# Two-layer vision tower: norms of tokens, first mixture and attention taken stream by stream, and the padded copy of v moved a phase earlier

**Profile.** One profiled execution on the slowest core, in us unless ns is written; L12 is line 12 of the kernel. 1 busy time (PEld: TensorE's weight loads), 2 busy tenths in 40 slices (PEclk: granted clock), 3 DMA queues, 4 the chain that ended last, 5 costly groups with the idle time before them and its releaser, 6 DMA issues. The chain is left out here.

```text
span 1044.8 us, 20427 instructions
## 1 busy us (share of the span) xinstructions
PE 938.8 (90%) x8471; PEld 837.1 (80%) x8471; DVE 540.0 (52%) x912; ACT 276.9 (27%) x474; POOL 280.8 (27%) x198
## 2 busy tenths in 40 slices
PE   8989896679499999996896886999999999999997
PEld 6856564467389999995784886888999999999997
DVE  1657799256620211101401896256666766776764
ACT  0322230021112111110334773222222232222221
POOL 0026300000135544532000776132222422322320
PEclk9888998568599999998798896989899999999999
DMA  8000000000589999983000001102233233233211
GB/s 293 2 1 0 1 3 4 4 28 1 196 334 322 321 340 315 339 279 70 2 1 1 3 1 61 61 1 100 77 107 123 77 110 119 83 111 112 77 47 47
DMA packets 22790, 108.98 MB, mean 104 GB/s; under 512 B 4645, under 2 KB 12517, under 8 KB 17221
## 3 DMA queue, kind: packets, MB, share of 16 engines
q0 software_dynamic: 8736, 61.35, 17.1%
q1 hardware_dynamic: 13988, 46.69, 13.1%
HBM read 100.50 MB, written 7.52 MB: 103 GB/s over the span
## 5 line engine op out<-in xcount | busy, mean ns | idle before, releaser
L1491 PE MATMUL tail_ps<-hi,wqkv_hi 128*128 128x392 f32 (+1 forms) x408 | 107.8, 346 | 0.0
L1491 PE MATMUL tail_ps<-hi,wqkv_lo 128*128 128x392 f32 (+1 forms) x408 | 107.4, 345 | 0.0
L1491 PE MATMUL tail_ps<-lo,wqkv_hi 128*128 128x392 f32 (+1 forms) x408 | 107.2, 344 | 0.0
L1153 PE MATMUL moe_ps<-moe_xt,moe_wt_area 128*128 128x128 f32 x832 | 98.8, 278 | 0.0
L1153 PEld LDWEIGHTS moe_ps<-moe_xt,moe_wt_area 128*128 128x128 f32 x832 | 96.7, 195 | 0.1
L1242 DVE TENSOR_SCALAR moe_yb<-moe_ps,row_gates 128x256 f32<-128x256 f32 x26 | 12.6, 484 | 160.7 <-PE moe_ps L1165 160.7
L1165 PE MATMUL moe_ps<-moe_wt_area,moe_hid 128*128 128x256 f32 x416 | 93.9, 380 | 0.0
L1625 DVE TENSOR_TENSOR tail_hlo<-tail_oT,tail_hhi 128x784 fp32r<-128x784 f32 (+1 forms) x51 | 66.9, 1311 | 47.6 <-ACT tail_hhi L1563 47.6
L1414 POOL CAST wqkv_hi<-raw 128x1536 fp32r<-128x1536 f32 x17 | 27.1, 1594 | 226.6 <-PE tail_ps L1504 226.6
L1165 PEld LDWEIGHTS moe_ps<-moe_wt_area,moe_hid 128*128 128x128 f32 x416 | 77.3, 191 | 9.3
L1563 ACT ACTIVATE tail_hhi<-tail_oT 128x784 fp32r<-128x784 f32 (+1 forms) x51 | 44.1, 865 | 131.6 <-DVE tail_oT L1637 126.3
(11 more groups left out here) (329 smaller groups left out, 1684.1 us busy)
## 6 DMA issues: line engine op xcount, KB each, us to landing
raw<-in_moe SPq DMA_DIRECT2D x17, 768.0 KB, 4.2
tail_stream_area<-gate_rows SPq DMA_DIRECT2D x8, 1184.0 KB, 5.6
y<-gate_rows SPq DMA_DIRECT2D x8, 1184.0 KB, 5.7
x_rows<-raw SPq DMA_DIRECT2D x5, 256.0 KB, 2.2
moe_wt_area<-sums SPq DMA_DIRECT2D x5, 256.0 KB, 4.0
raw<-in_wqkv SPq DMA_DIRECT2D x1, 1024.0 KB, 5.3
r<-in_patches SPq DMA_DIRECT2D x2, 432.0 KB, 4.5
k<-in_patches SPq DMA_DIRECT2D x1, 864.0 KB, 5.9
```

The source lines that it names most:

```text
L1153: last = pe.matmul(pu[b % 2][j // 4][:, j % 4, :], up_at(wt[b % WB], k, j), xt[b % 2][:, k, :], start=(k == 0), stop=(k == KH - 1))
L1491: last = pe.matmul(pu[j][:, 0:w], up_at(wt[b], k, j), xt[:, k, at], start=(n == 0), stop=(n == 5))
```

**Timings so far.**

- median of 3 runs: 1048.92 us (1043.19 to 1050.86)
- time of the profiled execution: 1046.63 us
- its span: 1044.8 us
- mean granted TensorE clock: 0.911
- busy: PE, PEld, DVE, ACT, POOL: 938.8, 837.1, 540.0, 276.9, 280.8 us

**Task.**

```python
h = _L0_tok_ref(x, ...)                          # embed, add positions, norm
h = h + _L0_attn_ref(_layernorm(h), ...)         # projections, wkv scan, norm of y, W_o
h = h + _L0_ffn_ref(_layernorm(h), ...)          # 8 experts, top 2
h = h + _L1_attn_ref(_layernorm(h), ...)         # q, k, v, differential softmax
h = h + _L1_ffn_ref(_layernorm(h), ...)          # 32 experts, top 6, and a shared one

def _layernorm(x, axis=-1, eps=1e-05):
    m = jnp.mean(x, axis=axis, keepdims=True)
    v = jnp.var(x, axis=axis, keepdims=True)
    return (x - m) / jnp.sqrt(v + eps)
```

**Change tried.** Three norms are taken stream by stream: the first norm together with the embedding, the norm of y merged into the staggered list that follows it, and the norm ahead of q/k/v together with the first of six groups of projections. The copy of v into rows of 32 is made by ScalarE in the tokens phase, between its evacuations of r for streams 1 and 2, in place of the start of the wkv phase.

```diff
 # tokens, TensorE (VectorE and ScalarE alike)
-in_turn([(0, embed)] + norm_stages_pe(pe, c, n0, 1, tokens_of) + norm_stages_pe(pe, c, n1, 4, residual_of) +
-          [(7, lora), (8, lambda s: mix(0, s)), (9, lambda s: project(0, s))])
+staggered([(0, embed)] + norm_stages_pe(pe, c, n0, 1, tokens_of))
+mean, var, spread = (stage for lag, stage in norm_stages_pe(pe, c, n1, 4, residual_of))
+in_turn([(4, mean), (5, var), (6, spread), (7, lora), (8, lambda s: mix(0, s)), (9, lambda s: project(0, s))])
...
 # tokens, ScalarE, behind the evacuation of each projection
 act.activation(dst[:, :, at[s]], c.ps[s][:, :, 0:CH], ACT.Copy).then_inc(evacuated, 1)
+if (f, s) == (3, 1):
+    act.wait_ge(evacuated, 3 * STREAMS)
+    act.activation(c.v_pad[:, :, :], by_row(c.v)[:, :, 0:BLK], ACT.Copy).then_inc(v_copied, 1)
...
+act.wait_ge(v_copied, 1)
...
 # wkv: the copy and the wait for it go
-pe.wait_ge(v_copied, 1)
-act.activation(v_pad[:, :, :], v[:, :, 0:BLK], ACT.Copy).then_inc(v_copied, 1)
...
 # first mixture, TensorE (VectorE and ScalarE alike)
-in_turn(norm_stages_pe(pe, c, ny, 0, y_of))
-staggered([(3, project_y)] + norm_stages_pe(pe, c, nx, NX_LAG, residual_of) + [(NX_LAG + 3, tile_logits)])
+mean, var, spread = (stage for lag, stage in norm_stages_pe(pe, c, ny, 0, y_of))
+staggered([(0, mean), (1, var), (2, spread), (3, project_y)] +
+          norm_stages_pe(pe, c, nx, NX_LAG, residual_of) + [(NX_LAG + 3, tile_logits)])
...
 # q/k/v, TensorE
-in_turn(norm_stages_pe(pe, c, nm, 0, residual_of) + [(3 + g, stage(g)) for g in range(GROUPS)])
+staggered([(0, mean), (1, var), (2, spread), (4, stage(0))])
+in_turn([(4 + g, stage(g)) for g in range(1, GROUPS)])
...
 # q/k/v, ScalarE and VectorE
-in_turn(norm_stages_act(act, c, nm, 0) + [(2, round_x)] + [(3 + g, stage(g)) for g in range(GROUPS)])
+staggered(norm_stages_act(act, c, nm, 0) + [(2, round_x), (4, stage(0))])
+in_turn([(4 + g, stage(g)) for g in range(1, GROUPS)])
...
-in_turn(norm_stages_dve(dve, c, nm, 0, ..., norm_scale_dve ...) + [(2, left_of_x)])
+staggered(norm_stages_dve(dve, c, nm, 0, ..., norm_scale_dve ...) + [(3, left_of_x)])
```

More of the change, by code:

```diff
@@ L266, in phase_tokens @@
         start_ready, zero_ready = sem("start_ready"), sem("zero_ready")
+        v_copied = sem("v_copied")
+        c.v_pad = c.raw_all[:, 2 * RAW - ROWS * BLK:2 * RAW].rearrange("p (r x) -> p r x", x=BLK)
         padded, left_step, reach_step, keys_step, keys_done = (
@@ L448, in apply_mix @@
                     last.then_inc(mix_applied, 1)
-                in_turn([(0, tokens)] + norm_stages_dve(dve, c, n0, 1, tokens_of, residual) +
-                          norm_stages_dve(dve, c, n1, 4, residual_of, mix_input) + [(8, lambda s: apply_mix(0, s))])
+                staggered([(0, tokens)] + norm_stages_dve(dve, c, n0, 1, tokens_of, residual))
+                in_turn(norm_stages_dve(dve, c, n1, 4, residual_of, mix_input) + [(8, lambda s: apply_mix(0, s))])
                 def leave(p):
@@ L525, in tanh_mix @@
                     act.activation(tanh_m[s][:, :], c.ps[s][:, 0, 0:CH], ACT.Tanh).then_inc(tanh_ready, 1)
-                in_turn(norm_stages_act(act, c, n0, 1) + norm_stages_act(act, c, n1, 4) + [(7, tanh_mix)])
+                staggered(norm_stages_act(act, c, n0, 1))
+                in_turn(norm_stages_act(act, c, n1, 4) + [(7, tanh_mix)])
                 for s in S2:
@@ L595, in phase_wkv @@
         state = c.raw_all[:, 2 * RAW - 4 * SLOTS * BLK:2 * RAW].rearrange("p (b n) -> p b n", b=4)
-        v_pad = c.raw_all[:, 2 * RAW - ROWS * BLK:2 * RAW].rearrange("p (r x) -> p r x", x=BLK)
         pa = [ctx.enter_context(nc.psum_tensor(f"wkv_pa{i}", [P, 1024], F32)) for i in range(AB)]
@@ L602, in phase_wkv @@
         q_ready, summed, z_ready, y_added, r_carried = sem("q_ready"), sem("summed"), sem("z_ready"), sem("y_added"), sem("r_carried")
-        v_copied = sem("v_copied")
         masked = sem("masked")
@@ L632, in turn @@
                     if n < GROUPS:
-                        g, source = n, v_pad
-                        pe.wait_ge(v_copied, 1)
+                        g, source = n, c.v_pad
                     else:
@@ L1216, in residual_of @@
                     return c.h[:, :, at[s]]
-                in_turn(norm_stages_dve(dve, c, ny, 0, y_of, affine))
-                staggered([(NX_LAG - 1, add)] +
+                staggered(norm_stages_dve(dve, c, ny, 0, y_of, affine) + [(NX_LAG - 1, add)] +
                           norm_stages_dve(dve, c, nx, NX_LAG, residual_of,
@@ L1265, in _ @@
             def _(act):
-                in_turn(norm_stages_act(act, c, ny, 0))
-                staggered(norm_stages_act(act, c, nx, NX_LAG))
+                staggered(norm_stages_act(act, c, ny, 0) + norm_stages_act(act, c, nx, NX_LAG))
                 act.wait_ge(exp_in, 1)
@@ L1755, in stage @@
                     return lambda s: project(g, s)
-                in_turn(norm_stages_pe(pe, c, nm, 0, residual_of) + [(3 + g, stage(g)) for g in range(GROUPS)])
+                mean, var, spread = (stage for lag, stage in norm_stages_pe(pe, c, nm, 0, residual_of))
+                staggered([(0, mean), (1, var), (2, spread), (4, stage(0))])
+                in_turn([(4 + g, stage(g)) for g in range(1, GROUPS)])
             @block.scalar
@@ L1786, in left_of_x @@
                                       ALU.subtract).then_inc(lo_done, 1)
-                in_turn(norm_stages_dve(dve, c, nm, 0, lambda s: c.h[:, :, at[s]],
-                                        lambda s: norm_scale_dve(dve, c, nm, s, n[s], xn[s][:, :, :])) + [(2, left_of_x)])
+                staggered(norm_stages_dve(dve, c, nm, 0, lambda s: c.h[:, :, at[s]],
+                                          lambda s: norm_scale_dve(dve, c, nm, s, n[s], xn[s][:, :, :])) + [(3, left_of_x)])
                 dve.wait_ge(c.attn_loaded, ATTN_LOADS * 16)
```

**Effect.** New time over old: 1.0138, so slower.

The kernel with the change took 1060.87 us (median of four runs, 1057.88 to 1065.45); the kernel before, run beside it, 1048.94 us (1043.19 to 1050.86). The ratio is 1.0138, with a 95% interval of 1.0095 to 1.018: slower by 1.4%, some 14.5 us. (It goes by undisturbed runs alone and is not the quotient of the two medians, which is 1.0114.) The profiled execution took 1063.5 us, its span is 1061.7 us and its mean granted clock 0.904.

The account below looks back on a forecast made before the run. The prediction took busy TensorE, or a chain over three engines, to set the pace where the change acts. Tokens, copy and norm of y summed as 0.5 - 1.3 - 2 = about -3 us, q/k/v 0: 1046 us, range 1038 to 1052.

Parts of the forecast that it names:

- q/k/v: Norm ahead of q/k/v, stream by stream: first projections begin earlier and end about when they did; 0 us.
- Tokens: Embedding with first norm: last embedding ends near 37.5 us, last norm exposed about 9, end near 46.5; perhaps 0.5 lost.
- Copy of v: Start of wkv: 1.97 us of copy leave it for gaps of ScalarE in the tokens phase; worth 1.1 to 2 us.
- Norm of y: Norm of y merged with the staggered list: wide products fill between variances, clock comes up earlier; 2 us gained.
- The strongest other side: First steps of merged norms: waits hold the clock low, norm of y loses 4 us, first q/k/v projections 3; 1055 us.

**Why the prediction was wrong.**

Predicted were 1046 us (1038 to 1052), measured 1060.87. The main cause is the order of work within a step in q/k/v: the change made TensorE wait for a square in three steps of the norm, in a phase that started at the low clock, and the stretch from the first mean until the first group of projections is evacuated grew from 23.5 to 32.4 us. That is 8.9 of the 16.9 us by which the two traces differ.

- *q/k/v, predicted 0 ("the first projections begin earlier and end about when they did"): this step failed.* Measured +8.9 us in the trace. The first projection came 19.56 us after the first mean instead of 13.36. The list of the change holds the variance of one stream ahead of the mean of the next. TensorE waited 1.59, 0.60 and 0.61 us for ScalarE's square, once in each of three steps. The granted clock was 0.50 from before the phase (490.2) until 527.8, among the first projections and 24 us into it. In the kernel before, the clock had fallen at the end of the mixture too (486.8 to 497.1), but it was back when the phase began at 498.2. With q/k/v put back alone the kernel took 1051.98 us, 0.35% over the kernel before (ratio 0.9992 to 1.0078), and q/k/v its old 23.53; with the q/k/v part alone the stretch was 32.04.
- *How the 8.9 divide.* With the same list started at full clock the stretch took 25.87 us, and with the waits filled by unused products and full clock throughout 25.37: stepping through the streams in this order costs about 2 us by itself, and the low start the other 6.5. The same stages with the next stream's mean ahead of the variance took 23.88 us, although they, too, started low: the clock was back at full after 3.6 us. With unused products in the waits of the unchanged order, again from a low start, it was back after 5.0 us: filling the waits is enough to bring it back. What share the short one-column products of the variance have in holding it low was not separated. The whole change in that order took 1050.57 us, ratio 1.0038 (0.9995 to 1.0081), where as made it has 1.0138 (1.0095 to 1.018): the order, in all three staggered lists, costs about 1% of the kernel. The level at the start is set ahead of the phase, in code that the q/k/v part leaves as it was, and looks in part like luck: of eight traces in which nothing was put ahead of q/k/v, four started it low and four at full clock, the latter with the clock back only 0.7 to 2.4 us before the first mean. Both traces with the norm in turn started full, so whether it would also lose from a low start is not shown; nor is the share of all executions that start low. The q/k/v part alone cost 5.6 us end to end (1.6 to 9.5), between the 2 and the 8.5 us of a high and a low start.
- *The Trainium skill*, page "TensorE: Matmul & The Clock Gate", section "What's actually happening", says that the throttled clock is the default and that activity releases it. The traces agree, with a limit: of two lists that both started at 0.50, the one with two means back to back left it 3.6 us later, the one with a mean and then a wait 24.0 us later, though TensorE counted as busy for 16.72 of its first 19.80 us. The section "HAM oscillation — how this bites in real kernels" describes loops in which DMA waits between bursts throttle the engine over and over. The falls here are of another kind: started at full clock, this list fell to half 9.2 us in, with no wait over 1.59 us, and the norm in turn in the kernel before fell 9.1 us in without any wait.
- *Tokens, predicted +0.5: measured +3.8 us.* The place of the last embedding was right (predicted to end near 37.5, ended at 37.9). Two things failed: the last stream's norm behind it took 10.1 us, not 9; and the sum stopped at the last residual (+1.9), where the path goes on. The second norm's means of all four streams stand behind the last spread in TensorE's list, so they no longer run beside the residuals: they ended 2.2 us behind the last residual before, and 4.1 us behind it now; that is where the other 1.9 came. With q/k/v put back, the tokens' loss was the same (first mixing product at 68.79 us; 65.14 before, 68.96 with the whole change).
- *Copy of v, predicted a gain of 1.1 to 2: measured about 0.* The wait of 1.10 us went, and the first sums came 1.3 us earlier within the phase; then TensorE fell to half clock and VectorE waited 1.44 us for it. From the end of the tokens' last product to the first mean of the norm of y it was 95.7 to 95.9 us in three kernels with the copy moved, 95.9 in the kernel before, and 94.4 to 95.9 in five others with the copy in its old place. A later wait took the gain back.
- *Norm of y, predicted a gain of 2 ("the clock should come up earlier"): it did not come up.* The first 21 us ran at 0.61, before at 0.60; from the norm's start to the routers' transposes 47.8 us instead of 46.4. Unmerged, this stretch took between 43.3 and 48.6 us in five other executions with the same code, so a loss is not shown; no gain is seen either.
- *The strongest other side* was stated with the right mechanism: waits in the first steps hold the clock low. It was put at 1055 us, with 3 us for q/k/v where 8.9 came and 4 for the norm of y where the trace has 1.4. At 0.6% over the kernel before it lies outside the stated range (1038 to 1052 us) and yet inside the class "within 1%", so it got no chance of its own; all that is slower by over 1% had 0.05. There lay the misjudgement: the 0.60 of the stretch ahead of the first mixture was read in the profile as something that the stagger would cure, and not as a warning. The level at which the phase starts was not among its conditions.
- *What stays open:* 4.2 us of the traced difference lie at the start of the tail, whose code is unchanged. It goes with the clock: 56.6 us at a mean granted clock of 0.83 in three traces (the kernel before, q/k/v put back, and the one whose waits were filled at full clock throughout), 58.5 to 60.8 us at 0.78 to 0.79 in the other six, which all have the norm of q/k/v stream by stream. Whether the change in q/k/v brings that later fall on was not isolated. The interval of the measured ratio, 10.0 to 18.9 us, holds the traced 16.9 us with and without it.

**What to carry to other kernels.**

When a chain over several engines is staggered, look at what stands behind the waiting instruction in the in-order list: put the work that is already ready (here the next stream's mean) ahead of the one that waits for the step just made. Read the granted clock at the moment at which a phase begins, not only its mean; a list of short bursts and waits that cost 2.3 us from full clock cost 8.5 and 8.9 from a low one here. And carry a sum on past the last changed instruction to the first one that stood on the path before, here the next norm's means and the carried state of wkv: a gain vanished and a loss doubled there.

**What the runs showed of the hardware that was not expected.**

- TensorE counted as busy for 16.72 of 19.80 us and its granted clock was 0.50 for the whole of them; busy share on the page does not tell the two levels apart.
- More work made the stretch shorter: with 36 more matmul instructions, from the same low start, 30.81 us instead of 32.04, as the clock came up 5.0 us in instead of 23.3. From a full start, 24 more instructions gave 25.37 us at a clock of 1.00 throughout; without them it was 25.87.
- The clock fell without a wait: in the norm in turn the trace shows no gap on TensorE from its first mean (498.2) to its last spread (510.0), with 64 one-column products between, and its granted clock went from 1.00 to 0.50 at 507.3; with q/k/v put back it fell 9.2 us in, too.
- Unchanged code varies with the granted clock: the start of the tail took 56.6 us at 0.83, and 58.5, 59.1 or 60.7 us at 0.78 to 0.79. And 31 runs of the kernel before lay between 1038.35 and 1057.84 us. A part worth 4 us of 1050 cannot be told from three runs, but can be read from the traces where the clock's stretches are laid beside it.
